# A transformer block with adaptive layer norm: the second gate row is summed over the partitions by GpSimd

## The edit

GpSimd sums `part` over the partitions into the gate's buffer (`partition_all_reduce`), in unit 9 behind its split of the output weights. The high and the low part of this row, and the two matmuls with ones, are gone. VectorE clamps the gate from the buffer in place of a PSUM bank, in unit 11 in place of unit 10. The first gate row keeps the old way.

```diff
+SUMMED_ON_PE = (ROW_GA, PAIR_1)
@@ gpsimd, unit u
                 for h in heads:
                     split_wo(h)
+                if PART_OF.get(u) == ROW_GB:
+                    pool.wait_ge(s_part, KT * (ROW_GB + 1))
+                    pool.partition_all_reduce(gates[:, GATE_B, :], part, P, bass.bass_isa.ReduceOp.add).then_inc(s_row, 1)
@@ scalar, unit u
-                if PART_OF.get(u) in (ROW_GA, ROW_GB):
-                    part_hi((ROW_GA, ROW_GB).index(PART_OF[u]))
@@ vector, row_finish
-                dve.tensor_scalar(gate_sign, ps[BANK_SUM][:, :], 0.0, 0.5, ALU.is_ge, ALU.subtract).then_inc(s_guard, 1)
+                row = gate if r == ROW_GB else ps[BANK_SUM][:, :]
+                dve.tensor_scalar(gate_sign, row, 0.0, 0.5, ALU.is_ge, ALU.subtract).then_inc(s_guard, 1)
                 dve.wait_ge(s_guard, steps + 1)
-                dve.scalar_tensor_tensor(gate, ps[BANK_SUM][:, :], 4.0, gate_sign, ALU.mult, ALU.mult).then_inc(s_guard, 1)
+                dve.scalar_tensor_tensor(gate, row, 4.0, gate_sign, ALU.mult, ALU.mult).then_inc(s_guard, 1)
@@ vector, unit u
-                if ends in (ROW_GA, ROW_GB):
-                    part_lo((ROW_GA, ROW_GB).index(ends))
+                if ends == ROW_GA:
+                    part_lo()
...
-                if ends in ROWS_DONE:
+                if ends in SUMMED_ON_PE:
                     row_finish(ends)
+                if PART_OF.get(u - 2) == ROW_GB:
+                    row_finish(ROW_GB)
@@ tensor, query_sums and unit u (the same in both)
-                if PART_OF.get(u - 1) in ROWS_DONE:
+                if PART_OF.get(u - 1) in SUMMED_ON_PE:
@@ tensor, modulation_row
-                if r in (ROW_GA, ROW_GB):
-
-                    pe.wait_ge(s_partlo, (ROW_GA, ROW_GB).index(r) + 1)
+                if r == ROW_GA:
+
+                    pe.wait_ge(s_partlo, 1)
```

More of the change, by code:

```diff
@@ L532, in v_hi, with part_hi @@
                 act.activation(v_hl[:, u % SLOTS, HI, :], v_sum[:, :], ACT.Copy).then_inc(s_vhi, 1)
-            def part_hi(n):
-                act.wait_ge(s_part, KT * ((ROW_GA, ROW_GB)[n] + 1))
+            def part_hi():
+                act.wait_ge(s_part, KT * (ROW_GA + 1))
                 act.activation(part_hl[:, HI, :], part, ACT.Copy).then_inc(s_parthi, 1)
@@ L598, in _ @@
             wqk_hi(1)
-            part_hi(0)
+            part_hi()
             wv_hi(1)
@@ L802, in row_part, with part_lo @@
                                              ALU.mult, ALU.add).then_inc(s_part, 1)
-            def part_lo(n):
-                dve.wait_ge(s_parthi, n + 1)
+            def part_lo():
+                dve.wait_ge(s_parthi, 1)
                 dve.tensor_tensor(part_hl[:, LO, :], part, as_f32(part_hl[:, HI, :]), ALU.subtract).then_inc(s_partlo, 1)
```

## The program it belongs to

```python
mod = (silu(c) @ wmod).reshape(8, 6, 1, 512)
sa, ca, ga, sb, cb, gb = (mod[:, i] for i in range(6))
ga = (2 * (ga >= 0) - 1) * maximum(abs(ga), 0.25)
gb = (2 * (gb >= 0) - 1) * maximum(abs(gb), 0.25)
h = layernorm(x) * (1 + ca) + sa              # x: (8, 512, 512)
x = x + ga * attention(h)                     # 16 heads of 128, softmax, output projection
h = layernorm(x) * (1 + cb) + sb
x = x + gb * ffn(h)                           # int32 weights, (w - 128) * scale, silu(gate) * up, hidden 1408
return x
```

## Baseline

| | |
|---|---|
| Time, median of 3 | 311.74 us (311.61 to 312.53) |
| Span of the profiled execution, slowest core | 309.4 us (cores: 308.3 to 309.4) |
| PE busy | 302.1 us, 98% |
| DVE busy | 225.5 us, 73% |
| ACT busy | 186.9 us, 60% |
| POOL busy | 128.9 us, 42%, 113 instructions |
| Chain that ended last | PE 92%, DMA 3%, DVE 1%, issue 1% |

### Profiler output for the unedited kernel

The page is one execution under the profiler, slowest core; times in us unless marked ns, Lnnn a source line. Parts: engine busy times, 40 slices in busy tenths (PEclk is TensorE's granted clock), DMA queues, the critical chain, the costliest instruction groups (busy, mean ns, idle before and its releaser), DMA issues.

```text
span 309.4 us, 4239 instructions; the slowest of 8 cores (308.3 to 309.4 us)
## 1 busy us (share of the span) xinstructions
PE 302.1 (98%) x1442; PEld 253.9 (82%) x1442; DVE 225.5 (73%) x405; ACT 186.9 (60%) x357; POOL 128.9 (42%) x113
## 2 busy tenths in 40 slices
PE   7999999999999999999999999999999999999993
PEld 7887888888888888888878888888878999888882
DVE  5778889788779878968888876858778857333334
ACT  5568566867858686666677695755891446343210
POOL 1144936889554654737185556534510210000002
PEclk9999999999999999999999999999999999999998
DMA  7994982387653971775435551500600019500003
GB/s 187 304 326 137 208 234 70 73 215 186 184 158 89 284 186 55 230 200 148 103 137 108 143 159 37 136 0 0 175 30 0 3 52 272 186 1 2 0 2 138
DMA packets 12727, 39.90 MB, mean 129 GB/s; under 512 B 1824, under 2 KB 2080, under 8 KB 12192
## 3 DMA queue, kind: packets, MB, share of 16 engines
q1 hardware_dynamic: 12272, 39.21, 46.0%
q10 hardware_dynamic: 432, 0.40, 0.4%
HBM read 38.55 MB, written 1.05 MB: 128 GB/s over the span
## 4 chain that ended last, share of the span: by engine, by line
PE 92%; DMA 3%; DVE 1%; issue 1%; SPq 1%; POOL 0%; POOLq 0%
PE bank L1024 88%; DMA w_int<-wmod_cols 3%; PE bank L1040 2%; PE bank L1102 1%; PE bank L1164 1%; SPq L308 1%; DVE bank L851 0%; POOL res L446 0%; PE bank L1151 0%; PE bank L1130 0%; PE bank L1105 0%; PE bank L1155 0%; PE bank L1135 0%; POOLq L80 0%; DVE silu L851 0%
## 5 line engine op out<-in xcount | busy, mean ns | idle before, releaser
L1024 PE MATMUL bank<-hT_hl,w_hl 128*128 128x512 f32 (+1 forms) x676 | 153.1, 382 | 0.0
L1024 PEld LDWEIGHTS bank<-hT_hl,w_hl 128*128 128x128 f32 x676 | 123.5, 188 | 24.8 <-issue 0.4
L380 POOL TENSOR_TENSOR w_hl<-wqkv_raw,w_hl 128x512 fp32r<-128x512 f32 x48 | 61.8, 1300 | 31.8 <-ACT w_hl L471 29.0
L1024 PE MATMUL bank<-wo_hl,v_hl 128*128 128x512 f32 x208 | 50.0, 390 | 0.0
L502 ACT ACTIVATE bank<-bank,neg_max 128x512 f32<-128x512 f32 x62 | 40.7, 656 | 11.2 <-DVE neg_max L716 11.2
L1024 PE MATMUL bank<-k_hl,q_hl 128*128 128x512 f32 x192 | 46.3, 390 | 0.0
L1024 PEld LDWEIGHTS bank<-wo_hl,v_hl 128*128 128x128 f32 x208 | 38.9, 188 | 8.0
L716 DVE TENSOR_REDUCE neg_max<-bank 128x1 f32<-128x512 f32 x64 | 42.1, 687 | 0.6 <-PE bank L1024 0.5
L1024 PEld LDWEIGHTS bank<-k_hl,q_hl 128*128 128x128 f32 x192 | 36.0, 188 | 7.9 <-issue 0.4
L401 POOL TENSOR_TENSOR wo_hl<-wo_raw,wo_hl 128x512 fp32r<-128x512 f32 x16 | 20.6, 1296 | 30.2 <-ACT wo_hl L485 30.2
L406 POOL TENSOR_TENSOR v_hl<-v_sum,v_hl 128x512 fp32r<-128x512 f32 x15 | 19.4, 1295 | 25.2 <-ACT v_hl L532 25.0
(11 more groups left out here) (140 smaller groups left out, 387.6 us busy)
## 6 DMA issues: line engine op xcount, KB each, us to landing
w_int<-wffn SPq DMA_DIRECT2D x15, 768.0 KB, 7.1
wqkv_raw<-wqkv SPq DMA_DIRECT2D x15, 512.0 KB, 6.1
wqkv_raw<-wqkv SPq DMA_DIRECT2D x18, 256.0 KB, 3.6
wo_raw<-wo SPq DMA_DIRECT2D x16, 256.0 KB, 3.2
wqkv_raw<-wffn SPq DMA_DIRECT2D x3, 768.0 KB, 6.2
w_int<-wmod_cols SPq DMA_DIRECT2D x4, 512.0 KB, 9.6
hF<-wmod_rows SPq DMA_DIRECT2D x4, 512.0 KB, 8.5
res<-x SPq DMA_DIRECT2D x4, 256.0 KB, 4.1
```

The costliest lines, as they stand in the source:

```text
L380: return pool.tensor_tensor(w_hl[:, h % 2, LO, cols], wqkv_raw[:, h % 2, a, :, :].rearrange("p k n -> p (k n)"), as_f32(w_hl[:, h % 2, HI, ...
L1024: ins = pe.matmul(out_, lhsT_hl(left), rhs_hl(right), start=start and n == 0, stop=stop and n == len(passes) - 1)
```

## Expected

The prediction took TensorE to bound the kernel where the change acts. From 311.7 us it took 0.7 for the two matmuls and added 2 for TensorE's waits through GpSimd's hold, giving 313.0 us, within 310.8 to 318.5.

## Measured

Change in run time: +3.6%.

The changed kernel takes 322.7 us (median of 5, 321.95 in the lowest), against 311.61 us for the kernel before in the same runs: a ratio of 1.0355, with a 95% interval of 1.0341 to 1.0369. That is 11.1 us slower, where 313.0 us and at most 318.5 were forecast. One execution of 361.1 us, with one die at a granted clock of 0.82, is left out of the ratio; the median of the other four is 322.5 us.

A forecast was written before the change was run, and what follows sets the result against it.

The forecast's parts named there:

- the right sign: The whole kernel: slower, 313.0 us, with chances of 0.54 for slower, 0.40 for the same and 0.06 for faster.
- the length of the hold: GpSimd's queue at the partition sum: held until about 163.5, with whatever it has to fetch and set up.
- some nine elementwise passes: The estimated hold of GpSimd by the unpriced sum instruction, until about 163.5; the nearest rows are passes of 1.3 us.
- the end of the kernel: If GpSimd has something to put back after its last addition, the kernel's end moves too; hence the range's far upper end.
- the late copy of v: ScalarE's copy of v, needed by TensorE for the projection, comes about 1 us too late.
- the late softmax: The softmax behind the copy of v on ScalarE, nearly 4 us late, costs TensorE about 1 us more.
- the slack: GpSimd behind the partial sums: it can be held to about 159.5 to 160 for nothing.
- The gate's finish only moves one unit later: VectorE's finish of the second gate row: moves one unit later, counted at no cost.
- The path: GpSimd's gating of output weights, ScalarE's copy of v at 164.52, TensorE's projection at 169.24.
- The gain from the two matmuls: TensorE in the second gate row's unit: two matmuls fewer, about 0.7 us being all that can be gained.
- the case in which idle time absorbs everything: The partition sum takes under 7 us with everything, GpSimd's idle time absorbs it, only 0.7 us saved shows: 311.1 us.

## Looking back

### Why the forecast had the right sign and too small a size

- **The main cause.** GpSimd was held for 15.9 to 18.6 us (cores 1 and 0), and only 3.25 us of that were the sum. Ahead of the instruction it changed its configuration and stood idle for 5.9 to 8.6 us, and behind it, before it could subtract again, for another 6.7 to 7.3. ScalarE waited 11.6 us for GpSimd's next product, TensorE 7.1 us for ScalarE's copy of v. Three kernels show it, beside 311.35 us for the kernel before: a sum of one element per partition in the same place, with the old matmuls kept, still took 318.25 us; three elementwise passes of about the sum's length in its place took 312.2; and the real sum in a stretch where GpSimd has nothing to do took 310.95. So the idle stretches alone give 6.9 of the 11.1 us; 1.9 come from the later finish of the gate (below); the rest, some 2 us, was not split further, and the sum's own 3.25 us stand in it.
- **The step that failed: the length of the hold.** The forecast let GpSimd go on at 163.5, 12.5 us after its last work and 11.2 after the partial sums were ready, priced as some nine elementwise passes. It went on at 169.60. The forecast had put work and fetching in one term ahead of the instruction's end. The instruction did end 11.8 us after the last work, but no measurement stood behind the nine passes, so that this part came near is luck. That GpSimd must also go back to its former state at once, ahead of its next ordinary instruction, was thought of only for the end of the kernel. That second stretch, 6.75 us, is the missing term. The Trainium skill (GPSIMD Engine Reference, Instruction dispatch) says that the first call of a newly loaded kernel pays about 6 us after the configuration changes, with no instruction to show it. The trace agrees with the sum in the feed-forward part (5.57 to 5.74 us on the eight cores), and shows up to 8.6 us in the attention part of the changed kernel.
- **What 6 us more of hold became.** The forecast priced the late copy of v at 1 us of waiting for TensorE and the late softmax at 1 us more. The first wait was 7.27 us by the start of the next products: past the slack, every microsecond of the hold is one of TensorE's (on the core with a hold 2.7 us shorter the wait was 2.6 us shorter). The slack itself was larger than forecast: the forecast had GpSimd held for nothing until 159.5 to 160, but 169.60 less 7.27 is 162.3. Its own next step, a copy of v only 1 us late after a hold until 163.5, fits 162.3 and not 160. The wait then brought a term that the forecast did not have: the granted clock fell to 0.50, 1.2 GHz, and 24 products took 7.06 us in place of 5.60.
- **"The gate's finish only moves one unit later" was wrong too.** In the kernel before it ended 1.4 us after TensorE had begun the next scores and pushed back VectorE's maxima of them by 1.1 us, which TensorE did not feel; in its new unit, with the softmax late, it pushed them back by about 3 us. With the finish two units later again the kernel took 320.8 us in place of 322.7; with three elementwise passes in place of the sum, and so with no hold, the finish in unit 11 still stretched unit 12 from 13.8 to 15.1 us. Two of its four operations were also slow beside GpSimd at work, 1.44 and 1.75 us against 0.69 each in the kernel before: the first now reads SBUF in place of PSUM, the last reads two operands from SBUF as it did before.
- **What was right.** The path (GpSimd's gated weights, ScalarE's copy of v, TensorE's projection) was the one that the trace shows. The gain from the two matmuls was put at 0.7 us, and the unit fell from 14.58 to 13.83; but the end of the wait that follows is set by GpSimd, so here TensorE only came to that wait 0.75 us earlier. And the case in which idle time absorbs everything, put at 311.1 us, is what the kernel with the sum in GpSimd's idle time shows: 310.95, or 0.4 us under the kernel before, though by the choice of the place and not by a short instruction.
- **What stays open.** The span grew by 10.4 of the 11.1 us; the profiled execution took 321.95 us, 0.75 under the median of the changed kernel, which covers the rest. That the stretches are the loading of other code onto GpSimd is what the Trainium skill makes of the same instruction in the section named above; the traces show the configuration instructions and the idle time, not what was moved, and each DMA queue has as many packets in the changed kernel as in the kernel before.

### What to carry to other kernels

Before a sum over the partitions is given to GpSimd in the middle of other work, count two idle stretches of 6 to 9 us around it beside its own time (other instructions may cost less: the mask at the kernel's start has the same change of configuration and waits 0.24 us), and place it where GpSimd has some 20 us with nothing that others wait for; here the same instruction cost 11 us in one place and nothing in the other. That an engine is 42% busy in the mean does not give it a slack of 18 us: ask how late its next product may come, and through which engine's order that lateness reaches the bottleneck. When a follow-up operation is moved to wait for such a result, check what it stands in front of in its new place.

### What the runs showed of the hardware

- The change of configuration itself is not what takes long. The kernel before has the same two instructions ahead of its mask for the identity matrix, at 1.2 us, with 0.24 us of idle time; ahead of the sum over partitions they cost 5.6 to 9.2 us, and ahead of the first subtraction behind it 6.7 to 7.8.
- The stretch ahead of the sum was 5.57 to 5.74 us on all cores in the feed-forward part, and 5.88 to 9.17 us in the attention part of the three kernels that had it there (the changed kernel, the one with the gate's finish two units later, and the one with a sum of one element). What makes the difference was not tested.
- Some VectorE instructions that read SBUF took longer beside GpSimd. The clamp's first operation, 128x512 read from SBUF, took 1.44 us beside GpSimd at work and 0.42 us with GpSimd idle (from PSUM it takes 0.69). Beside the sum over partitions a VectorE subtraction of 0.69 us took 2.61 on seven cores (timeline of VectorE with the sum in the feed-forward part), and on the eighth a copy of 0.43 us took 2.56. By the Trainium skill (SBUF — State Buffer, SBUF: two separate sides) the two engines share a pair of ports that one of them holds for a whole instruction; the trace agrees that one waits for the other, but not in the end of the wait: 255.58 + 2.61 is 258.19, and the sum, whose times in the profile are rough, ends at 258.65.

```profile
253.66 0.69 DVE L991 TENSOR_TENSOR v_hl<-prob,v_hl 128x512 fp32r<-128x512 f32 x1
...
255.58 2.61 DVE L991 TENSOR_TENSOR v_hl<-prob,v_hl 128x512 fp32r<-128x512 f32 x1
```
